# Loading the first experts' small tensors during the routing, and reordering two ScalarE instructions at the attentions' start

**Trace summary.** One profiled execution on the slowest core, in us unless ns is written; L12 is line 12 of the kernel. 1 busy time (PEld: TensorE's weight loads), 2 busy tenths in 40 slices (PEclk: granted clock), 3 DMA queues, 4 the chain that ended last, 5 costly groups with the idle time before them and its releaser, 6 DMA issues. The chain is left out here.

```text
span 1679.5 us, 50228 instructions
## 1 busy us (share of the span) xinstructions
PE 1479.6 (88%) x17142; PEld 1237.9 (74%) x17143; DVE 985.4 (59%) x2196; ACT 880.9 (52%) x1626; POOL 838.1 (50%) x1145
## 2 busy tenths in 40 slices
PE   6999999999998299999689999999999925999958
PEld 4777777777776199999668888888888713888746
DVE  3666666666664323333236777777777558777745
ACT  3677777777775144444156566656665422333333
POOL 3566766656664111111146666666766414333275
PEclk7999999999998599999889999999999855999979
DMA  5121121111000611111212222222111041333377
GB/s 145 35 73 59 53 78 59 48 34 34 23 26 9 257 32 37 37 34 35 72 46 61 78 73 90 73 66 73 40 48 34 18 144 49 130 129 129 117 233 236
DMA packets 63184, 127.98 MB, mean 76 GB/s; under 512 B 11106, under 2 KB 35870, under 8 KB 59590
## 3 DMA queue, kind: packets, MB, share of 16 engines
q1 hardware_dynamic: 52798, 99.03, 18.1%
q0 software_dynamic: 10320, 28.07, 6.0%
HBM read 94.77 MB, written 32.29 MB: 76 GB/s over the span
## 5 line engine op out<-in xcount | busy, mean ns | idle before, releaser
L1008 DVE TENSOR_REDUCE a_mx<-a_SM 100x2 bf16<-100x722 f32 x384 | 351.4, 915 | 219.9 <-PE a_SM L453 215.2
L730 ACT ACTIVATE a_Pr<-a_ST 120x1600 f32<-120x1600 f32 (+3 forms) x192 | 225.0, 1172 | 134.6 <-PE a_ST L485 132.7
L780 POOL TENSOR_TENSOR a_rstd<-a_ve,a_powers 100x1 f32<-100x1 f32 x192 | 119.1, 620 | 161.5 <-DVE a_ve L978 161.3
L453 PE MATMUL a_SM<-a_KT,a_QM 32*100 32x362 f32 x768 | 155.4, 401 | 44.6 <-DVE a_mx L1008 40.0
L495 PE MATMUL a_M<-a_Pr,a_V 120*32 120x100 f32 (+3 forms) x4608 | 176.9, 257 | 0.0
L495 PEld LDWEIGHTS a_M<-a_Pr,a_V 120*32 120x32 f32 (+3 forms) x4608 | 136.3, 121 | 21.4 <-issue 12.7
L453 PEld LDWEIGHTS a_SM<-a_KT,a_QM 32*100 32x100 f32 x768 | 62.6, 159 | 102.2 <-DVE a_mx L1008 75.9
L854 POOL TENSOR_TENSOR a_cl<-a_ct,a_ch 128x724 fp32r<-128x724 f32 x62 | 107.2, 1728 | 43.1 <-DVE a_o L1050 43.1
L1531 PEld LDWEIGHTS e_PH<-e_xT,e_wS 128*128 128x128 f32 x1024 | 120.7, 194 | 4.4 <-issue 2.8
L1531 PE MATMUL e_PH<-e_xT,e_wS 128*128 128x128 f32 x1024 | 121.2, 277 | 2.3 <-DVE e_xT L1610 2.3
L383 PE MATMUL a_M<-a_wvh,a_ch 128*120 128x256 f32 (+1 forms) x384 | 120.9, 315 | 2.6 <-ACT a_KF L615 2.6
(11 more groups left out here) (219 smaller groups left out, 3860.6 us busy)
## 6 DMA issues: line engine op xcount, KB each, us to landing
w<-in_E_w SPq DMA_DIRECT2D x24, 1024.0 KB, 6.9
a_ct<-in_ctx SPq DMA_DIRECT2D x64, 362.0 KB, 3.0
gated_rows<-g_hs SPq DMA_DIRECT2D x57, 256.0 KB, 2.4
keep_rows<-a_keep SPq DMA_DIRECT2D x64, 100.0 KB
tile_rows<-e_y SPq DMA_DIRECT2D x32, 128.0 KB
X<-in_E_b SPq DMA_DIRECT2D x1, 4096.0 KB, 17.6
x_rows<-X SPq DMA_DIRECT2D x32, 100.0 KB
g_xr<-x_rows SPq DMA_DIRECT2D x25, 128.0 KB, 3.8
```

Source lines behind the costliest of these rows:

```text
L453: last = nc.tensor.matmul(SM[0:LQ, half, 0:LKP], QM[b.p][rows, chunk, m, :], KT[b.p][rows, chunk, :], start=True, stop=True)
L730: nc.scalar.activation(Pr[0:n, s, :].rearrange("p (r q) -> p r q", r=GROUPS), ST[0:n, :, 0:PER * LQ], ACT.Exp, scale=SCALE).then_inc(exp_d ...
L780: nc.gpsimd.tensor_tensor(rstd[k][:], ve[k][:].to_broadcast([LQ, n]), powers[:, 0:n], ALU.pow).then_inc(rstd_ready[k], 1)
L1008: V_.tensor_reduce(pair, SM[0:LQ, :, 0:LK], AX_X, ALU.max).then_inc(max_done, 1)
```

**Old kernel.**

| what | value |
| --- | --- |
| time, median of 3 | 1679.92 us |
| the profiled execution: its time, and its span | 1681.28 us, 1679.5 us |
| mean granted TensorE clock | 0.936 of full speed |
| TensorE matmul busy | 1479.6 us (88%) |
| VectorE, ScalarE, GpSimd busy | 985.4, 880.9, 838.1 us |
| first attention, first routing (from the start of the span) | 0 to about 553, 555 to about 574 us |
| first experts | 574.67 to about 828 us |
| granted clock from 580 to 590 us | 0.50 |

**Task.**

```python
# x (32, 100, 256), ctx_1024 (32, 361, 256), float32
x = x + _L0_xattn_ref(_layernorm(x), ctx_1024, ...)      # 16 heads, scale 1/sqrt(16)
x = x + _L0_ffn_ref(_layernorm(x), ...)                  # E = 8, F = 1024
x = x + _L1_xattn_ref(_layernorm(x), ctx_1024, ...)      # 8 heads, layernorms and Wo inside
x = x + _L1_ffn_ref(_layernorm(x), ...)                  # top 2 of 8
...
def _L0_ffn_ref(input_features, centroids, ln_g, ln_b, w1, b1, w2, b2):
    x = input_features.reshape(-1, D)
    assign = jnp.argmax(x @ centroids.T, axis=1)
    onehot = jax.nn.one_hot(assign, E)
    xhat = (x - mu) * jax.lax.rsqrt(var + LN_EPS)
    xn = xhat[None] * ln_g[:, None, :] + ln_b[:, None, :]
    h = jax.nn.relu(jnp.einsum('etd,efd->etf', xn, w1) + b1[:, None, :])
    y = x[None] + jnp.einsum('etf,edf->etd', h, w2) + b2[:, None, :]
    alpha = jax.nn.sigmoid(x @ centroids.T)
    a = alpha.T[:, :, None]
    gated = a * y + (1.0 - a) * x[None]
    return jnp.einsum('te,etd->td', onehot, gated)
```

**Change tried.** The four small tensors of the first experts are allocated and issued in the first routing's stage, on the same SyncE queue, ahead of the down weights; TensorE's own wait for them is taken out, ScalarE's and VectorE's stay. Three scratch tiles of the routing are allocated only in the second layer. In both attentions' fronts the two ScalarE instructions change places.

```diff
@@ attention, scalar engine
             act.wait_ge(loaded, FIRST_LOADED)
+            input_rows(fixed(0))
             copy_k(fixed(0), 0)
-            input_rows(fixed(0))
             act.wait_ge(pads_set, 4)
@@ routing, tiles
-        pr = sb("pr", [LQ, NB, E])
-        M = [sb(f"M{k}", [LQ, NB, E]) for k in range(2)]
+        pr = sb("pr", [LQ, NB, E]) if layer == 1 else None
+        M = [sb(f"M{k}", [LQ, NB, E]) for k in range(layer + 1)]
@@ routing, sync engine
             for dst, src in consts:
                 sp.dma_start(dst[:], src).then_inc(loaded, 16)
+            for dst, src in env["small"]:
+                sp.dma_start(dst, src).then_inc(env["small_loaded"], 16)
             for dst, src in env["second"]:
                 sp.dma_start(dst, src).then_inc(env["second_loaded"], 16)
@@ expert_tiles
-        lng = sb("lng", [128, E * DC])
-        lnb = sb("lnb", [128, E * DC])
-        b1 = sb("b1", [128, E * FC])
-        b2 = sb("b2", [128, E, D])
+        lng, lnb, b1, b2 = (dst for dst, _ in env["small"])
+        small_loaded, SMALL = env["small_loaded"], 16 * len(env["small"])
...
-            for dst, src in small:
-                sp.dma_start(dst[:], src).then_inc(small_loaded, 16)
...
-            pe.wait_ge(small_loaded, 16 * len(small))
             rows(0, True)
...
-            act.wait_ge(small_loaded, 16 * len(small))
+            act.wait_ge(small_loaded, SMALL)
...
-            dve.wait_ge(small_loaded, 16 * len(small))
+            dve.wait_ge(small_loaded, SMALL)
@@ program
                 if layer == 0:
...
+                    places = [inner.enter_context(nc.sbuf_tensor(f"e0_{n}", shape, F32)) for n, shape in (
+                        ("lng", [128, E * DC]), ("lnb", [128, E * DC]), ("b1", [128, E * FC]), ("b2", [128, E, D]))]
+                    sources = (mine["lng"], mine["lnb"], mine["b1"], mine["b2"].partition_broadcast(128))
+                    env["small"] = [(p[:], s) for p, s in zip(places, sources)]
+                    env["small_loaded"] = inner.enter_context(nc.semaphore("small_loaded0"))
                 else:
...
+                    env["small"] = []
```

More of the change, by code:

```diff
@@ L1230, in routing @@
         seq_f = sb("seq_f", [128, NT])
-        second = sb("second_choice", [128, NT])
         if layer == 1:
+            second = sb("second_choice", [128, NT])
             by_token = sb("by_token", [LQ, 4, NB])
@@ L1453, in expert_tiles @@
         PY = ctx.enter_context(nc.psum_tensor(tag + "PY", [128, 2, 512], F32))
-        small_loaded = sem("small_loaded")
         turns = env["pool_turns"]
@@ L1467, in expert_tiles @@
         y_stored = [sem(f"y_stored{p}") for p in range(2)]
-        small = [(lng, t["lng"]), (lnb, t["lnb"]), (b1, t["b1"]),
-                 (b2, t["b2"].partition_broadcast(128))]
         block = ctx.enter_context(nc.Block())
```

**Predicted.** At the seam from first routing to first experts TensorE was taken to bound the time. 1679.92 - 3.9 (seam) - 0.1 (fronts) = 1675.9 us; predicted 1676.0 us, range 1673.2 to 1679.6.

**After the run.** Run time stayed within half a per cent, down by 0.28%.

The changed kernel took 1675.82 us (median of 13 runs, 1670.25 to 1678.03), the kernel before 1679.74 us in the same sessions (13 runs, 1677.30 to 1683.13). The medians differ by 3.9 us, or 0.23%. The ratio worked out over all these runs is 0.9972 with a 95% interval of 0.9963 to 0.9981, that is 0.28%, or between 3.2 and 6.2 us.

What follows compares the result with a forecast made beforehand.

Steps and rivals of the forecast that it cites:

- the fronts: Start of both attentions: normalising first saves 0.06 us in the first, no more in the second, 0.1 us together.
- the seam: From the first routing to the first experts: TensorE's wait for the small tensors goes, about 3.9 us saved.
- what is left: At the first experts' start: the first tile's gather, moving between 580 and 582 us, transposes at about 582.2.
- follow everything issued before it: Case for the first gather: the extra weights ahead bring it to about 584.5 us, only 1.5 us saved.
- slipped in: Case for the first gather: it slips in among the weights as before, or earlier, 4 to 5 us saved.
- The bytes are only reordered: First experts: down weights end at about 585 us, before their first user at about 595, so the saving stays.
- The pairing that gave 0.06 us: First attention's front: rows ready at 10.19 us, negated identity at 10.13, TensorE waiting for both; 0.06 us saved.
- Slower: First experts: gathers starved until after 586 us, first tiles later and longer at half clock, 1684 us; slower: chance 0.04.

**Why the prediction was right.**

- **The main cause.** The gain is TensorE's wait for the first experts' small tensors, which were issued after 8 MB of down weights on the same queue and moved after them: their many small packets came only from about 581 us on, though they were issued from 574.67. With them issued ahead of the weights and the fronts left alone the kernel took 1676.11 us, for 1680.34 before (ratio 0.9976, 0.9965 to 0.9987). With only the fronts changed it took 1680.41. Both changes together measured 1675.82 us for 1679.74; 1676.0 was forecast. That the two meet within 0.2 us is closer than the runs can tell, as the interval of the gain goes from 3.2 to 6.2 us. The time of 3.90 us at the seam is the firmer agreement. Small tensors issued in the routing but behind the weights were not run.
- **The seam's size.** Forecast were transposes at about 582.2 us and 3.9 us saved. Counted from the issue of the first gather, TensorE's transposes start after 6.25 us where they started after 10.15: 3.90 us. The idle time before them is now ended by the gather.
- **What the wait turns into.** The forecast had the gather as what is left, and left open whether it has to follow everything issued before it. It does not: its packets move from 579.8 us on, while weights issued long before it still fill the engines until 584 to 585. It slipped in as it had in the kernel before (from 580.2, 4.3 us after its issue, for 4.4). The Trainium skill, in "DMA: Bandwidth & Descriptors", section "Queues, rings and completion order", says that each DMA engine goes round between the queue rows with work, a packet at a time. By that the gather passes weights already queued, and the trace agrees in this (0.09 MB of the gather beside 0.76 MB of weights from 580 to 582 us). What held its first packet back for 4.4 us no run shows.
- **It is still held up.** With three of the eight weight transfers issued only after the first gather had landed, the transposes came 3.06 us after its issue, and the kernel took 1674.28 us. About 3.2 us of the changed kernel's 6.25 are thus due to weight traffic, over 2 of them ahead of the gather's first packet. At the first down product 1.74 us of this were left, as the second gather then met the weights and outlasted the first up product.
- **The bytes are only reordered.** The forecast had the weights end at about 585 us and their first user at about 595. They ended between 584 and 586 and the down product started at 594.33, so the saving stayed: 3.90 us at the transposes, 4.00 at the down product.
- **The fronts.** The forecast was 0.1 us for both, because TensorE also waits for GpSimd's negated identity. That holds as no gain: 1680.41 us with only the fronts changed, for 1680.34. The step behind it was too fine, though. It took from one profile that the identity is ready 0.06 us ahead of the rows. In the five later profiles TensorE was always released by the identity, in two of them with the old order, and its first transposes started between 10.36 and 10.99 us. In three of the five GpSimd's instruction L788 ahead of the identity took 0.65 to 0.81 us in place of 0.27, which no edit explains. The pairing that gave 0.06 us was that one profile's: with GpSimd at the same time and the new order the transposes came 0.02 us sooner (10.36 for 10.38), and normalising first has nothing to give when the identity comes last anyway.
- **Slower.** The feared starving of the gathers until after 586 us did not happen: the first landed by 581.6 and the second hid behind the first up product.

**What to carry to other kernels.**

Where a stage starts with a wait, look at what is queued in front of the tensor it waits for, not at that tensor's size: 1 MB behind 8 MB of weights cost 3.9 us here that the order of issue alone gave back. Then ask which transfer becomes the last one, and whether it meets the same traffic. Here this was a gather of 0.13 MB, and it put a floor under the gain. Taking the wait out on one engine alone gained nothing that could be measured here (1680.97 us for 1680.34), as the next engine in the chain waited for the same tensor.

**What the runs showed of the hardware.**

A gather of 128 rows took about twice as long in the company of weight transfers: 6.25, 6.34, 6.43 and 6.36 us from issue to the transposes it releases with weights or small tensors filling the engines, 3.06 us once they had run out. In the changed kernel its first packet moved 4.4 us after the issue, and at most 2.0 us after it with the other traffic gone; the packets themselves then took about 1.4 and 1.0 us. So the delay came for the most part before any packet of the gather moved. What it waited for in that time is not shown.

In the second attention's front VectorE's update of the first rows (L990, two operands in SBUF) took 0.48 us in the profile of before and 1.2 to 1.9 us in the five others. The timeline of the changed kernel there, and of the kernel before:

```profile
831.93 1.89 DVE L990 SCALAR_TENSOR_TENSOR X<-a_yg,alpha,X 100x256 f32<-100x256 f32 x1
832.57 0.96 POOL L935 TENSOR_TENSOR a_cl<-a_ct,a_ch 128x362 fp32r<-128x362 f32 x1
```

```profile
836.32 0.48 DVE L990 SCALAR_TENSOR_TENSOR X<-a_yg,alpha,X 100x256 f32<-100x256 f32 x1
837.63 0.96 POOL L935 TENSOR_TENSOR a_cl<-a_ct,a_ch 128x362 fp32r<-128x362 f32 x1
```

In the five profiles it overlaps GpSimd's subtraction (L935), and it ends 0.29 or 0.30 us after that does (831.93 + 1.89 = 833.82 for 832.57 + 0.96 = 833.53). In the kernel before it was over 0.83 us ahead of the subtraction. The Trainium skill, in "SBUF — State Buffer", section "SBUF: two separate sides", says that VectorE with two SBUF inputs and GpSimd reading SBUF lock each other out for a whole instruction, the one that starts first going first. The trace agrees with the exclusion; by the recorded starts VectorE would have been first in four of the five, and yet it ended last. From the second attention's first load to its first transposes it was 11.11 us in the profile of before, and 12.1 to 12.6 in the five others, in both orders of the front. That this microsecond comes from the overlap was not tested. It does not reach the end: the changed profile, 0.99 us behind here, had made up 0.91 of it by the first load of the second routing, and the kernel with only the fronts changed shows the late transposes too and took 1680.41 us for 1680.34.
